# First layer of an interaction network: seven product tiles become six and a half

### What does this kernel compute?

```python
x0 = e                                                   # (2048, 39, 16), gathered from 39 tables
z0 = einsum('bid,bjd->bdij', x0, x0).reshape(B, D, 39 * 39)
cur0 = relu(einsum('bdk,kl->bld', z0, W0))               # W0: (1521, 128)
next_h, direct0 = split(cur0, 2, axis=1)
z1 = einsum('bid,bjd->bdij', x0, next_h).reshape(B, D, 39 * 64)
cur1 = relu(einsum('bdk,kl->bld', z1, W1))               # W1: (2496, 128)
z = sum(concatenate([direct0, cur1], axis=1), axis=-1)
y = relu(relu(concatenate([z, dense_ctx], 1) @ W_top1 + b_top1) @ W_top2 + b_top2) @ W_top3
```

### Which lines change?

The five copies get four more rows each (121), the second group of tiles loses its third tile, and what pairs are left, 62 of them, go into a half tile. Its two factors are loaded on their own into `rest_x`: bank 0's columns on rows 0 to 63, bank 1's on rows 64 to 127. VectorE multiplies both at once in the last slab of a phase, and TensorE takes it with four matmuls of 64 rows and 256 columns. The weights are placed to match.

```diff
-SHIFTS = [[0, 0, 0], [0, 6, 9], [1, 31, 20], [4, 18, 27], [6, 2, 3]]
-K0 = 3 * FIELDS
+SHIFTS = [[0, 0, 0], [1, 2, 12], [23, 7, 20], [29, 11, 33], [26, 25, 9]]
+STEP, MORE = 10, 4
+K0 = 3 * FIELDS + MORE
+REST_RUNS = [(0, 0, FIELDS), (FIELDS, 4, 6), (FIELDS + 6, 14, 6), (FIELDS + 12, 24, 6), (FIELDS + 18, 34, 7)]
+KREST = 64
-GROUPS0 = [[(0, 1), (1, 2), (2, 3), (3, 4)], [(0, 2), (1, 3), (2, 4)]]
+GROUPS0 = [[(0, 1), (1, 2), (2, 3), (3, 4)], [(0, 2), (1, 3)]]
+W0_TILES = len(PAIRS0) + 1
...
+        rest_x = sb("rest_x", [PART, 2, BANK])
-        w0_sb = sb("w0_sb", [K0, len(PAIRS0), CH])
+        w0_sb = sb("w0_sb", [PART, W0_TILES, CH])
...
# load_shift, for each of the five copies
+                    src = bass.AP(x_dram.tensor, base + STEP * t * BLOCK_COLS, [[BLOCK_COLS, MORE], [1, COLS]])
+                    sp.dma_start(to[3 * FIELDS:K0, t, :], src).then_inc(signals[t], 16)
+
+            def load_rest(x_at, p, signal):
+                for bank in range(2):
+                    for row, field, many in REST_RUNS:
+                        for side in range(2):
+                            at = field + STEP * side if row else field
+                            src = bass.AP(x_dram.tensor, x_at + p * COLS + at * BLOCK_COLS + bank * BANK,
+                                          [[BLOCK_COLS, many], [1, BANK]])
+                            sp.dma_start(rest_x[bank * KREST + row:bank * KREST + row + many, side, :],
+                                         src).then_inc(signal, 16)
...
             load_shift(0, 0, shift_x, first_shift)
+            load_rest(0, 0, first_rest)
             load_shift(0, 1, tile_x[:, 1], [shift_loaded_1] * len(SHIFTS))
+            sp.wait_ge(made, N0)
+            load_rest(0, 1, shift_loaded_1)
             load_x(0, 0)
...
                     load_shift(x_next, 0)
+                    load_rest(x_next, 0, shift_loaded)
...
                     load_shift(x_next, 1)
+                    load_rest(x_next, 1, shift_loaded)
...
# VectorE, multiply, first layer
-                                            tiles[0:K0, u:u + many, cols], ALU.mult).then_inc(made, 1)
+                                                   tiles[0:K0, u:u + many, cols], ALU.mult)
+                    if slab.last and slab.bank:
+                        last = nc.vector.tensor_tensor(prod[:, slot, many, :], rest_x[:, 0, :], rest_x[:, 1, :],
+                                                       ALU.mult)
+                    last.then_inc(made, 1)
...
# TensorE, multiply
+                if slab.layer == 0 and slab.last and slab.bank:
+                    for piece in range(0, BANK, PIECE):
+                        for bank in range(2):
+                            half = slice(bank * KREST, (bank + 1) * KREST)
+                            at = bank * BANK + piece
+                            last = nc.tensor.matmul(acc0[:, at:at + PIECE], w0_sb[half, len(PAIRS0), :],
+                                                    prod[half, slot, many, piece:piece + PIECE], start=False,
+                                                    stop=True, skip_group_check=True)
                 last.then_inc(used, 1)
```

More of the change, by code:

```diff
@@ L139, in cin_kernel @@
         y_now = small[HALF:HALF + 1, :]
-        w0b_sb = prod[0:K0, 0].rearrange("p t c -> p (t c)")[:, 0:len(PAIRS0) * CH].rearrange(
+        w0b_sb = prod[:, 0].rearrange("p t c -> p (t c)")[:, 0:W0_TILES * CH].rearrange(
             "p (c l) -> p c l", l=CH)
@@ L170, in cin_kernel @@
         first_shift = [sem(f"first_shift_{t}") for t in range(len(SHIFTS))]
+        first_rest = sem("first_rest")
         shift_loaded = sem("shift_loaded")
@@ L202, in cin_kernel @@
         y_stored = sem("y_stored")
-        SHIFT_SEM = 16 * 3 * len(SHIFTS)
+        SHIFT_SEM = 16 * (4 * len(SHIFTS) + 4 * len(REST_RUNS))
         X_SEM, H_SEM = 16 * XT, 16 * HT
@@ L516, in multiply @@
                     (t, u), cols = slab.group[0], slice(at, at + BANK)
-                    nc.vector.tensor_tensor(prod[0:K0, slot, 0:many, :], tiles[0:K0, t:t + many, cols],
-                                            tiles[0:K0, u:u + many, cols], ALU.mult).then_inc(made, 1)
+                    last = nc.vector.tensor_tensor(prod[0:K0, slot, 0:many, :], tiles[0:K0, t:t + many, cols],
+                                                   tiles[0:K0, u:u + many, cols], ALU.mult)
[3 more added lines that the diff above has]
+                    last.then_inc(made, 1)
                     return
@@ L603, in _ @@
             at = PAIRS0.index(PARTED0[0])
-            w0_parted = w0_sb[:, at:at + len(PARTED0), :]
+            w0_parted = w0_sb[0:K0, at:at + len(PARTED0), :]
             dve.wait_ge(w1_in, 16)
@@ L617, in _ @@
                     for t in range(len(SHIFTS)):
-                        dve.wait_ge(first_shift[t], 16 * 3)
+                        dve.wait_ge(first_shift[t], 16 * 4)
+                if i == N0 - 1:
+                    dve.wait_ge(first_rest, 16 * 4 * len(REST_RUNS))
                 if i == N0:
@@ L704, in multiply @@
                 for c, pair in enumerate(whole(slab.group, slab.split)):
-                    w = w1_sb[:, WHOLE1.index(pair), :] if slab.layer else w0_sb[:, PAIRS0.index(pair), :]
+                    w = w1_sb[:, WHOLE1.index(pair), :] if slab.layer else w0_sb[0:K0, PAIRS0.index(pair), :]
                     last = nc.tensor.matmul(acc, w, prod[0:rows, slot, c, :], start=slab.first and c == 0,
@@ L799, in w0_rows, with place @@
     import numpy as np
-    first = np.full((K0, len(PAIRS0)), -1)
-    second = np.full((K0, len(PAIRS0)), -1)
+    first = np.full((PART, W0_TILES), -1)
+    second = np.full((PART, W0_TILES), -1)
     seen = set()
+    def place(rows, c, i, j):
+        if (min(i, j), max(i, j)) in seen:
+            return
+        seen.add((min(i, j), max(i, j)))
+        first[rows, c] = i * FIELDS + j
+        if i != j:
+            second[rows, c] = j * FIELDS + i
     for c, (t, u) in enumerate(PAIRS0):
@@ L805, in w0_rows @@
             for r in range(FIELDS):
[L806 to L812, removed]
+                place(q * FIELDS + r, c, (r + SHIFTS[t][q]) % FIELDS, (r + SHIFTS[u][q]) % FIELDS)
+        for r in range(MORE):
+            place(3 * FIELDS + r, c, (STEP * t + r) % FIELDS, (STEP * u + r) % FIELDS)
+    for row, field, many in REST_RUNS:
+        for r in range(many):
+            i = field + r
+            place([row + r, KREST + row + r], len(PAIRS0), i % FIELDS, (i + STEP) % FIELDS if row else i)
     assert len(seen) == FIELDS * (FIELDS + 1) // 2
```

### Where does the old version spend its time?

One profiled execution on the slowest core, in us unless ns is written; L12 is line 12 of the kernel. 1 busy time (PEld: TensorE's weight loads), 2 busy tenths in 40 slices (PEclk: granted clock), 3 DMA queues, 4 the chain that ended last, 5 costly groups with the idle time before them and its releaser, 6 DMA issues.

```text
span 1613.8 us, 15331 instructions
## 1 busy us (share of the span) xinstructions
PE 1475.6 (91%) x4528; PEld 841.8 (52%) x4528; DVE 1429.6 (89%) x1093; ACT 486.8 (30%) x508; POOL 1002.0 (62%) x642
## 2 busy tenths in 40 slices
PE   0284999999999999999999999999999999999998
PEld 0142555565555555565555655555555655555545
DVE  0274999989999899999999899998999899998994
ACT  0021333333332333233232333333233333323321
POOL 7787888888878478686868868685886810000000
PEclk9997999999999999999999999999999999999999
DMA  3678687767767777766778676766867676676410
GB/s 95 137 180 193 152 196 169 191 145 172 170 169 167 185 166 173 178 146 163 162 186 194 146 177 161 182 164 149 202 161 177 149 175 157 168 173 166 106 36 0
DMA packets 112619, 255.67 MB, mean 158 GB/s; under 512 B 23667, under 2 KB 54107, under 8 KB 112565
## 3 DMA queue, kind: packets, MB, share of 16 engines
q1 hardware_dynamic: 92132, 249.68, 62.9%
q0 software_dynamic: 20416, 5.43, 3.8%
q10 hardware_dynamic: 16, 0.01, 0.0%
HBM read 236.40 MB, written 18.62 MB: 158 GB/s over the span
## 4 chain that ended last, share of the span: by engine, by line
PE 65%; DVE 20%; issue 8%; DMA 3%; POOL 2%; SPq 1%; ACT 0%; DVEq 0%; POOLq 0%; ACTq 0%
PE acc L706 37%; DVE prod L523 10%; PE acc L716 9%; PE acc L712 7%; PE acc L713 7%; DVE low L534 7%; POOL emb L348 2%; PE ps_m L739 2%; DVE cur L580 1%; SPq L229 1%; PE ps_m L729 1%; PE ps_m L731 1%; DMA tile_x<-x_dram 1%; DMA shift_x<-x_dram 1%; DVE cur L585 1%
## 5 line engine op out<-in xcount | busy, mean ns | idle before, releaser
L348 POOL DMA_INDIRECT emb<-in_tbl,ids_now x624 | 993.6, 1592 | 298.1 <-issue 186.8
L706 PE MATMUL acc<-prod,w_sb 128*128 128x512 f32 (+1 forms) x2048 | 939.3, 596 | 22.9 <-DVE prod L517 18.9
L523 DVE TENSOR_TENSOR prod<-tile_x,tile_h 128x1280 f32<-128x1280 f32 x512 | 737.9, 1485 | 39.9 <-PE acc L716 33.0
L458 ACT ACTIVATE high<-prod 128x1024 fp32r<-128x1024 f32 (+2 forms) x320 | 365.9, 1143 | 972.8 <-PE acc L716 687.9
L706 PEld LDWEIGHTS acc<-prod,w_sb 128*128 128x128 f32 (+1 forms) x2048 | 387.4, 190 | 392.2 <-issue 362.0
L534 DVE TENSOR_TENSOR low<-prod,high 128x1024 fp32r<-128x1024 f32 (+2 forms) x320 | 423.7, 1324 | 2.0 <-ACT high L458 2.0
L712 PE MATMUL acc<-high,w_high 128*128 128x512 f32 (+1 forms) x704 | 408.4, 580 | 0.0
L517 DVE TENSOR_TENSOR prod<-shift_x 117x2048 f32<-117x2048 f32 x124 | 250.0, 2018 | 108.1 <-DMA shift_x<-x_dram 81.5
L713 PE MATMUL acc<-high,w_low 128*128 128x512 f32 (+1 forms) x704 | 277.9, 395 | 0.0
L716 PE MATMUL acc<-low,w_high 128*128 128x512 f32 (+1 forms) x704 | 223.3, 406 | 55.7 <-DVE low L534 55.2
L716 PEld LDWEIGHTS acc<-low,w_high 128*128 128x128 f32 (+1 forms) x704 | 125.2, 188 | 113.6 <-DVE low L534 88.9
(11 more groups left out here) (39 smaller groups left out, 170.7 us busy)
## 6 DMA issues: line engine op xcount, KB each, us to landing
tile_x<-x_dram SPq DMA_DIRECT2D x160, 512.0 KB, 8.0
shift_x<-x_dram SPq DMA_DIRECT2D x465, 156.0 KB
tile_h<-h_dram SPq DMA_DIRECT2D x128, 512.0 KB, 7.8
emb<-in_tbl,ids_now POOLq DMA_INDIRECT x624, 2.4
h_dram<-next_h SPq DMA_DIRECT2D x32, 256.0 KB
x_dram<-emb_t SPq DMA_DIRECT2D x30, 256.0 KB, 2.5
tile_x<-x_dram SPq DMA_DIRECT2D x15, 156.0 KB
x_dram<-emb_t SPq DMA_DIRECT2D x32, 56.0 KB, 2.1
```

Source lines behind the costliest of these rows:

```text
L348: nc.gpsimd.indirect_dma_start(out=emb[:, p, f * DIM:(f + 1) * DIM], out_offset=None, in_=tables[f], in_offset=bass.IndirectOffsetOnAxis(a ...
L458: nc.scalar.activation(high[0:rows, part, 0:slab.split, :], prod[0:rows, slot, tiles, :], ACT.Copy).then_inc(high_made, 1)
L523: last = nc.vector.tensor_tensor(prod[:, slot, :, piece:piece + PIECE], tiles[:, :, cols], h[:, u:u + 1, cols].broadcast_to([PART, XT, PIE ...
L706: last = nc.tensor.matmul(acc, w, prod[0:rows, slot, c, :], start=slab.first and c == 0, stop=slab.last and not slab.split and c == many - 1)
```

### How long did it take before?

| | |
|---|---|
| time, median of 3 runs | 1614.37 us (1614.18 to 1614.74) |
| the profiled execution | 1615.59 us, its span 1613.8 us |
| TensorE matmul busy | 1475.6 us (91%), 4528 instructions |
| TensorE weight load busy | 841.8 us (52%) |
| VectorE busy | 1429.6 us (89%) |
| ScalarE / GpSimd busy | 486.8 / 1002.0 us |
| chain that ended last | TensorE 65%, VectorE 20%, issue 8%, DMA 3% |
| DMA, over the span | 158 GB/s, 112619 packets |

### What was predicted before the run?

The prediction took TensorE to be the bound where the change acts: 1614.4 us, less 20.6 saved on matmuls, plus 5 for turning to narrow matmuls, plus 4 at the start, makes 1603 us, range 1591 to 1618.

### What happened to the run time?

Run time went up by 0.78%.

The changed kernel takes 1627.28 us (1624.87 to 1628.36, four runs) against 1614.55 us before: a ratio of 1.0078, 95% interval 1.0062 to 1.0094. It is slower by 12.7 us. The profiled execution's span went from 1613.8 to 1625.5 us, by 11.7 us.

The account below looks back on a forecast made before the run.

Parts of the forecast that it names:

- what TensorE saves in each phase: First-layer phases on TensorE: half-tile matmuls take 1.08 us instead of 1.72, saving 0.64 us a phase, 20.6 us in all.
- TensorE's time in the first layer counts whole: First layer: TensorE is the bound, so its saved time, 20.6 us, shortens the kernel in full; VectorE's hardly counts.
- The overlap of matmuls on different halves of the rows: Half tile on TensorE: neighbouring matmuls assumed to overlap, five steps of eight, 1.08 us instead of 1.72 us.
- Turning to the half tile and back: TensorE's turning to narrow matmuls in the first-layer phases: a guessed cost of 5 us in all.
- VectorE saves time off the path: First-layer products on VectorE: 0.4 us less a phase, off the path, so not counted in the forecast time.
- The loads land in time in steady state: Loads grow from 15 issues (6.92 us) to 40, about 18 us of a 48 us phase, and should still land in time.
- The opening's 4 us: Start: second phase's product some 10 us later behind 50 more issues and a wait; TensorE's waits swallow part, 4 us charged.
- The way to the other side that was named: Half tile: the row halves don't run together, nothing saved, the start's 4 us remain, 1618 us; slower was given 0.18.

### Why was the prediction wrong?

Forecast was 1603 us (1591 to 1618), faster by 11 us; it came out slower by 12.7 us, at 1627.28. The cause in one sentence: 14.5 us are lost in the opening, before the second block's first layer starts, about half of them through a wait for the half tile's loads, which are not yet needed there, and what TensorE saves in each phase (0.56 us, where 0.64 were forecast) lies, in three phases of four, where TensorE only waits longer for VectorE, so that 29 phases win back 2.7 us.

- **"TensorE's time in the first layer counts whole": this step failed.** It was concluded from the kernel before, where in 1300 us VectorE's products wait 55.6 us for TensorE and TensorE 25.5 us for VectorE's low parts (the remainders of the split tiles). What decides is where in the phase these waits end. VectorE's last wait in a phase ends with TensorE's first slab (the first group of tiles) of the first layer; after that VectorE paces TensorE through the second layer, until TensorE waits for low parts. One fp32 matmul repeated in that first slab cost 0.85 us in nearly every phase (1652.3 us); the same matmul repeated in the second slab cost 0.84 us in one phase of four and nothing in the other three (1634.0 us). With the half tile's matmuls left out altogether, TensorE was busy 28.4 us less and the kernel took 1628.5 us, not less than the 1627.3 with them. The change's saving lies behind the first slab.
- **The overlap of matmuls on different halves of the rows: right, though no row had shown it, and its two sizes missed in opposite directions.** The eight instructions start every 0.11 us, where ordinary ones of the same width start every 0.215. The Trainium skill, TensorE: Matmul & The Clock Gate, Part 3, says that matmuls in distinct row groups run concurrently; the trace agrees, by those numbers. Eight such steps are 0.86 us, where the prediction had 1.08. Turning to the half tile and back costs 0.3 us more in a phase (1.16 us from the start of its turn to the next matmul), 9 to 10 us over 32 phases, where 5 were guessed. Together 0.56 us are saved in a phase, and the prediction's terms make 0.48.
- **VectorE saves time off the path: the trace fits, though no run tried it alone.** VectorE was busy 13.3 us less, and from 200 to 1500 us its products waited 5.0 and 3.6 us longer for TensorE. Its first-layer products lie ahead of the wait that ends with TensorE's first slab.
- **The loads land in time in steady state: right.** From 200 to 1500 us no compute engine waits for a load, though the DMA engines are busier than before (0.77 of the time instead of 0.71).
- **The opening's 4 us: mis-sized; it measured 14.5.** The prediction had the first product of the first block's second phase come 10 us later, behind the added loads, and TensorE's waits swallow all but 4. It came 8.4 us later, but the waits swallowed none: the low part of a first-phase slab stands behind that product in VectorE's order, so TensorE could not end the first phase, and `next_h` (the first layer's output) and the second layer moved by 10.0 us. The other 4.5 us come from the second block's first product, whose semaphore now waits for the half tile's loads as well; the prediction did not look there. With the half tile's loads on a semaphore of their own, waited for at the slab that uses them, the second block's first layer started 7.0 us late instead of 14.5 and the kernel took 1616.9 us, ratio 1.0013 (0.9997 to 1.0028); some 3 us of that time are a shorter last stretch at a higher granted clock, which the semaphore does not explain.
- The way to the other side that was named, row halves that don't run together (1618 us), was not what happened: they do, and the time still came out above 1618.

SyncE's order is part of the opening: the 20 half-tile loads of the first block's second phase were issued at 80.74 us, when the first phase's half-tile product (80.03 to 80.72) had read their buffer, and everything behind them in the queue waited too. The Trainium skill, DMA: Bandwidth & Descriptors, Anatomy of one DMA — SWDGE (gpsimd) path, says that a semaphore wait happens on the issuing sequencer before dispatch, not in the DMA engines; the trace agrees, with the end of that product and the first issue, 80.72 and 80.74 us.

### What carries over to other kernels?

When two engines wait for each other once in every round, find the instruction that each wait ends at, and ask whether the saved work stands before or behind it; work behind it became waiting here in three phases of four, on an engine that was busy 90% of the time. Repeating one instruction at either place is a cheap way to learn this: the same 0.86 us in each of 32 phases cost 25 us in all in the first slab and 7 us in the second. A new load that joins an existing semaphore delays all that this semaphore guards, so wait for it where it is first read, and see what stands behind that wait in the engine's order.

### What did the runs show of the hardware?

Taking work from TensorE lowered its granted clock in places. With the half tile's matmuls left out, TensorE waits longer for a low part, and behind that wait its clock falls. TensorE's rows of that run:

```profile
329.38 0.73 PE L747 MATMUL acc<-low,w_high 128*128 128x512 f32 x2 [2.52 <-DVE low L563]
329.95 4.43 PE L737 MATMUL acc<-prod,w_sb 128*128 128x512 f32 x6
...
335.61 2.73 PE L737 MATMUL acc<-prod,w_sb 128*128 128x512 f32 x6
```

TensorE stood still for 2.52 us, and from 330.5 to 333.5 us its granted clock is 0.50 of full, the lower of its two levels (1.2 GHz). Six matmul instructions take 4.43 us there and 2.73 at full clock. In the changed kernel the same wait is 1.26 us long, and the clock stays at 1.00. These are two successive stretches of the run without the half tile's matmuls, each from one phase's first product to the next one's, and then the same two of the changed kernel (stretch, its us, busy us of each engine, granted clock as a share of full, DMA share, GB/s):

```profile
304.66:351.69 47.03, 44.51 (x137) 25.86 (x136) 45.72 (x39) 13.58 (x13) 38.50 (x30) 0.96 0.82 186
351.69:400.71 49.02, 48.24 (x159) 28.48 (x158) 42.59 (x33) 18.03 (x23) 21.83 (x16) 1.00 0.67 167
```

```profile
306.37:353.40 47.03, 45.73 (x148) 26.38 (x147) 45.72 (x40) 14.77 (x16) 38.50 (x30) 1.00 0.83 185
353.40:401.22 47.82, 47.82 (x163) 28.33 (x162) 42.59 (x33) 16.85 (x20) 21.81 (x16) 1.00 0.69 171
```

The first stretch has 1.2 us less matmul work and longer waits, and a mean granted clock of 0.96 instead of 1.00. It lasts the same 47.03 us, and the one behind it, in which TensorE is busy nearly throughout, lasts 1.2 us longer. Such a jolt comes in one phase of eight, four times in the run, 4.8 us in all. That the clock causes it is read from the rows and was not tried by itself. So a small part of why leaving out the half tile gained nothing may be the clock; in the other phases, from the third on, the two kernels keep step within 0.25 us.

The end of the program, from the last first-layer phase on, shows the clock too. With the same matmuls left to do, the changed kernel took 110.0 us for it at a mean granted clock of 0.95, and the one in which the half tile's loads have their own semaphore 107.0 us at 0.98. A difference of 3 us between two profiled executions of this kernel can come from there alone.
